# The product with the values in one stretch: second tile alone, or halves in the second and third

**Profile.** The page is one execution under the profiler, slowest core; times in us unless marked ns, Lnnn a source line. Parts: engine busy times, 40 slices in busy tenths (PEclk is TensorE's granted clock), DMA queues, the critical chain, the costliest instruction groups (busy, mean ns, idle before and its releaser), DMA issues.

```text
span 1543.3 us, 25490 instructions
## 1 busy us (share of the span) xinstructions
PE 1471.5 (95%) x8970; PEld 1159.9 (75%) x8970; DVE 1025.9 (66%) x2472; ACT 763.2 (49%) x1632; POOL 295.8 (19%) x331
## 2 busy tenths in 40 slices
PE   6899999989999799999999999998999999999998
PEld 6898988875666566666666666665889999999997
DVE  6777763665658666866766676675577667676763
ACT  4566662435555466566666666665353222222221
POOL 0000001260551605000000000021234233333321
PEclk9999999998999999999999999999999999999999
DMA  9423104023552200100000000001006645555341
GB/s 348 155 67 107 49 1 164 1 110 129 170 155 92 69 2 29 35 12 1 30 7 19 12 1 28 1 1 33 28 4 138 140 116 125 121 120 127 86 103 58
DMA packets 78182, 115.58 MB, mean 75 GB/s; under 512 B 7447, under 2 KB 51813, under 8 KB 77797
## 3 DMA queue, kind: packets, MB, share of 16 engines
q1 hardware_dynamic: 74981, 105.50, 24.0%
q0 software_dynamic: 3072, 8.39, 1.7%
HBM read 95.00 MB, written 18.87 MB: 74 GB/s over the span
## 4 chain that ended last, share of the span: by engine, by line
PE 60%; DVE 3%; ACT 2%; issue 2%; DVEq 0%; ACTq 0%
PE PS L67 13%; PE PS L68 12%; PE PS L69 12%; PE PS L2593 7%; PE PS L2605 6%; PE PS L2581 5%; PE PS L2620 3%; ACT c_pr L2689 1%; DVE c_sm L2798 1%; DVE c_c L2773 0%; DVE c_pr L2807 0%; PE PS L1902 0%; DVE X L1132 0%; DVE c_u L2811 0%; ACT c_pt L2698 0%
## 5 line engine op out<-in xcount | busy, mean ns | idle before, releaser
L1975 ACT ACTIVATE d_hf<-PS,C 128x512 f32<-128x512 f32 x160 | 109.1, 690 | 266.2 <-PE PS L69 266.2
L2698 ACT ACTIVATE c_pt<-PS 100x512 f32<-100x512 f32 x256 | 138.9, 595 | 142.1 <-PE PS L2593 141.8
L945 POOL CAST d_h<-d_hf 128x512 fp32r<-128x512 f32 x160 | 127.9, 811 | 309.3 <-DVE d_hf L2057 251.7
L67 PE MATMUL PS<-d_w,d_h 128*128 128x256 f32 x640 | 183.2, 286 | 1.4 <-issue 1.4
L69 PE MATMUL PS<-d_w,d_h 128*128 128x256 f32 x640 | 181.1, 283 | 0.0
L68 PE MATMUL PS<-d_w,d_h 128*128 128x256 f32 x640 | 181.1, 283 | 0.0
L2689 ACT ACTIVATE c_pr<-c_sm,c_mn 128x400 f32<-128x400 f32 x256 | 158.4, 626 | 28.2 <-DVE c_mn L2798 28.1
L2798 DVE CUSTOM_DVE_ANT_0 c_sm<-PS,c_mw 128x400 f32<-128x400 f32 x256 | 136.0, 568 | 28.2 <-PE PS L2581 23.5
L950 DVE TENSOR_TENSOR d_h<-d_hf,d_h 128x512 fp32r<-128x512 f32 x160 | 131.8, 880 | 13.6 <-POOL d_h L945 13.6
L2593 PE MATMUL PS<-ident,c_pr 128*100 128x128 f32 x1024 | 138.6, 278 | 0.0
L2057 DVE TENSOR_TENSOR d_hf<-d_hf,d_wb 128x512 f32<-128x512 f32 x128 | 90.2, 712 | 70.9 <-ACT d_hf L1975 70.4
(11 more groups left out here) (310 smaller groups left out, 3190.7 us busy)
## 6 DMA issues: line engine op xcount, KB each, us to landing
d_wb<-wscratch SPq DMA_DIRECT2D x64, 512.0 KB, 7.5
a_cT<-ctxT SPq DMA_DIRECT2D x4, 1601.0 KB, 7.8
a_raw_nat<-ctx SPq DMA_DIRECT2D x4, 1536.0 KB
zs<-e_zero SPq DMA_DIRECT2D x2, 2944.0 KB, 22.7
ys<-e_y SPq DMA_DIRECT2D x46, 128.0 KB, 1.7
e_z<-zs SPq DMA_DIRECT2D x10, 512.0 KB, 4.2
d_w1r<-l_w SPq DMA_DIRECT2D x10, 512.0 KB, 3.7
d_w2r<-l_w SPq DMA_DIRECT2D x10, 512.0 KB, 5.0
```

Of the source, the lines that this page charges most:

```text
L67: pe.matmul(out, w[0], x[0], start=first, stop=False)
L945: i = eng.tensor_copy(mem["h"][b % 2][0][:, m, :], mem["hf"][:, m, :])
L1975: act.activation(memD["hf"][:, m, :], PS[:, m, :], ACT.Silu, bias=C[:, b1 + g * 4 + m:b1 + g * 4 + m + 1]).then_inc(DM["act"], 1)
L2698: act.activation(c_pt[u % 2][0:KW, h, :, i * P:(i + 1) * P], PS[0:KW, BT + h, :].rearrange("p (t q) -> p t q", q=P), ACT.Copy).then_inc(F[ ...
```

**Starting point.**

- median of three runs: 1542.93 us
- the profiled execution's own time: 1545.27 us
- its span in the profile: 1543.3 us
- TensorE busy: 1471.5 us (95%)
- VectorE busy: 1025.9 us (66%)
- ScalarE busy: 763.2 us (49%)
- GpSimd busy: 295.8 us (19%)
- TensorE busy from 800 to 900 us: 98.69 of 100 us
- instances of the product with the values (L2605): 551.5 to 1063.5 us
- mean granted clock: 0.987

**Task.**

```python
def _L1_xattn_ref(q, k, v, mask, Wq, Wk, Wv, Wo, bo):
    h, d = 16, 64
    scale = d ** (-0.5)
    ...
    qh = heads_split(q @ Wq)
    kh = heads_split(k @ Wk)
    vh = heads_split(v @ Wv)
    dots = jnp.einsum('bhid,bhjd->bhij', qh, kh) * scale
    dots = jnp.where(mask[:, None, :, :], mask_value, dots)
    attn = jax.nn.softmax(dots, axis=-1)
    out = jnp.einsum('bhij,bhjd->bhid', attn, vh)
    out = out.transpose(0, 2, 1, 3).reshape(b, n, h * d)
    return out @ Wo + bo
...
x = x + _L1_xattn_ref(_layernorm(x, axis=-1), ctx_1024, ctx_1024, mask_BxSxS2_bk1, ...)
```

**Change tried.** The function `attend` no longer takes a half: it does all four blocks of 100 context rows in one go, with its waits at the front and its semaphore at the end, and is called only at the second tile (`i == 1`). At the third tile TensorE has scores, turn and, in some units, layer norm's turned blocks. Instructions and operands are the same, nothing on the other engines is touched.

```diff
-            def attend(u, half):
+            def attend(u):
                 ph, p, b, pair = place(u)
-                if half == 0:
-                    pe.wait_ge(F["t_out_act"], 2 * QT * (u + 1))
-                    pe.wait_ge(F["v_out"], 4 * (ph + 1))
-                    pe.wait_ge(F["q_lo"], min(u + 3, UNITS))
-                for t in (2 * half, 2 * half + 1):
+                pe.wait_ge(F["t_out_act"], 2 * QT * (u + 1))
+                pe.wait_ge(F["v_out"], 4 * (ph + 1))
+                pe.wait_ge(F["q_lo"], min(u + 3, UNITS))
+                for t in range(4):
                     for h in range(2):
                         last = pe.matmul(PS[h * DH:(h + 1) * DH, BU, :],
                                          c_v[ph % 2][0:KW, t, p * P + h * DH:p * P + (h + 1) * DH],
                                          c_pt[u % 2][0:KW, h, t, :], start=t == 0, stop=t == 3, skip_group_check=True)
-                if half == 1:
-                    last.then_inc(F["u"], 1)
+                last.then_inc(F["u"], 1)
...
-                        if 1 <= u <= UNITS:
-                            attend(u - 1, i - 1)
+                        if i == 1 and 1 <= u <= UNITS:
+                            attend(u - 1)
```

**Predicted.** TensorE was taken to set the pace in the third sublayer's attention. Stalls of 11 us (context units), 8 us (split units) and 14 us (others) made 33 us, taken as 30 us for overlap: 1573 us, range 1556 to 1584 us.

**After the run.** New time over old: 1.0364, so slower.

The kernel after takes 1596.61 us (1594.74 to 1604.51, eight runs) against 1542.26 us before (1538.99 to 1546.19, eight runs). The ratio is 1.0364, with a 95% interval of 1.0342 to 1.0387: slower by 54 us, where 31 us were forecast, and outside the forecast range. The profiled execution has a span of 1593.3 us against 1543.3 us; its mean granted clock is 0.981 against 0.987.

A forecast was written before the change was run, and what follows sets the result against it.

The forecast's parts named there:

- the product costs the same in one stretch: TensorE, third sublayer's attention: the product with the values costs the same either way, one half holding the chain for 1.87 us.
- the queries would wait for c_u's bank: Fourth tile: scores 1.87 us later delay exponentials, normalising and c_u's low half, which frees the bank the queries write.
- slacks of about 1.0 us in a plain unit, 0.4 us with a weight split and none with a context: Time to spare before the queries stall: about 1.0 us without a split, 0.42 us with one; context units already stall.
- Plain units: Units without a split, counted among some 17 others: slack about 1.0 us, new stall 0.8 us each, 14 us together.
- Six units with a split: Six further units that split a weight: a new stall of about 1.4 us each, 8 us together.
- Six units with a context: Six units that load a context and already stall: waits grow by the whole 1.87 us each, 11 us together.
- some 17 other units would lose 0.8 us each: Units outside the six with a context and six with a split: 0.8 us each, 14 us together.
- the new waits would partly overlap with layer norm's: New waits may overlap with existing ones on layer norm's turned blocks, so 33 us was taken as 30 us.
- the end of the stretch would cost next to nothing: Last intervals of the third sublayer's attention: no term of their own in the 33 us sum over units.
- only waits count: TensorE in the third sublayer's attention: the loss was summed from stalls alone, 33 us, with no term for its clock.

**Why the prediction came out too low.**

**Main cause.** The third tile has become short for TensorE: 1.99 us from its scores to those of the fourth tile. Nothing was taken from the other engines. The third tile's scores start 3.6 us behind the start of the product instead of 1.9 us, so ScalarE's exponentials and VectorE's normalising, which work on these scores, come later in the unit. TensorE reaches the keys and queries of the fourth tile almost as early as before. Whatever stands behind those exponentials in ScalarE's and VectorE's lists comes too late, and TensorE stalls. The proof is in both directions. With TensorE's new order kept and side work put ahead (the copy of the product, c_u, out of its bank, the splits of weights and contexts, layer norm's two halves), the kernel took 1550.7 us instead of 1596.6. With TensorE's order of before and only ScalarE's copy of c_u put later, it took 1569.2 us. Below, a unit's time is that from its copy of c_u to the next one's, 31 intervals in all.

**That the product costs the same in one stretch: nearly right.** It took 3.58 us, two halves twice 1.87 us, so it was even 0.16 us shorter. With the whole product at the third tile instead the kernel took 1540.7 us, ratio to before 0.9996 (0.998 to 1.0011).

**That the queries would wait for c_u's bank, with slacks of about 1.0 us in a plain unit, 0.4 us with a weight split and none with a context: right as a mechanism.** The wait for c_u at the queries grew from 8.4 to 30.2 us. With three of the product's four blocks at the second tile and one at the third, which moves 0.93 us instead of 1.87 us, a plain unit kept its 16.05 us, so the slack is real. By kind of unit:

- Plain units, 0.8 us each forecast: eight became longer by 0.80 to 0.95 us, 6.9 us together.
- Six units with a split, 1.4 us each and 8 us together forecast: 11.1 us. Three lost 1.45 to 1.48 us. Two with a larger weight lost 1.72 and 1.74 us. The one with two splits lost 3.22 us; it had waited for c_u for 1.43 us before already, so it had no slack, and its clock fell.
- Six units with a context, 1.87 us each and 11 us together forecast: 12.4 us. That the sum is so near is partly luck. The seven waits of 8.4 us on c_u before were not all in such units: four were, three were in others, and the remaining two context units waited for layer norm's turned blocks (ZT). Of the 12.4 us, 9.0 are idle time, and 3.4 are busy time, most of it where the clock was lower.

**That some 17 other units would lose 0.8 us each, and that the new waits would partly overlap with layer norm's: wrong. This is the term that was mis-sized most.** Eight of the 17 are the plain ones. Eight others work on a layer norm or on the sum in front of it. They lost 14.3 us, 1.8 us each, where 6.4 us were forecast: five that had not waited before lost 1.40 to 1.47 us, the other three 1.70, 2.30 and 3.17 us. The turned blocks stand behind the same exponentials, and the keys wait for them ahead of the queries: that wait grew from 4.3 to 15.7 us, with two of its eight stalls in context units. The existing waits did not absorb the new ones but grew with them: the three before, of 2.39, 0.97 and 0.96 us, became 4.11, 2.83 and 2.83 us. With only the copy of c_u put early the kernel took 1571.4 us, with 16.2 us of waits on ZT left, so this is a branch of its own; with layer norm's halves put ahead too, none was left.

**That the end of the stretch would cost next to nothing: wrong.** The sum counts 29 units. 28 are told above, so it has at most 0.8 us for the last three intervals, and these became 6.7 us longer. The interval between the copies of c_u in the 29th and 30th units went from 15.34 to 21.27 us. VectorE's normalising, two instructions, took 4.72 us there instead of 0.77 while GpSimd was splitting weights for the next sublayer. Before the change the same meeting cost less: two pairs took 1.57 and 2.48 us, and TensorE waited 0.61 us. After it TensorE waited 2.97 us.

**That only waits count: wrong.** The prediction had no term for TensorE's clock. After each of seven stalls of 1.99 to 4.11 us the granted clock was at its lower level, 0.50 (1.2 GHz), for several microseconds; in the kernel before this happened twice. TensorE was busy for 501.9 us instead of 491.8 us with the same matmuls, 10 us more, and 9.2 us of that lie in the seven intervals with a lower clock. By the Trainium skill, "TensorE: Matmul & The Clock Gate", section "What's actually happening", the clock has two levels, 1.2 and 2.4 GHz, set by how busy TensorE has been of late. The trace shows both levels: at the lower one matmuls of 128x512 start 0.42 us apart, otherwise 0.23 us.

Together: 41 us of added idle time (waits on c_u 21.8, on ZT 11.4, on c_mn 7.2, the rest small) and 10 us of added busy time make the 51 us by which the stretch grew. The losses by kind of unit above hold both. The forecast had 33 us of waits, reduced to 30 us for an overlap that did not come.

**What to carry to other kernels.**

When one engine's work is moved within a loop, write down for each later result that it waits for how long the chain runs from the last thing that moved, and compare it with the engine's own time to that point. Do it for every kind of iteration and every result: an existing wait on the same chain grows by the whole amount, it absorbs nothing, and freeing one gate lets the next show. To the sum of the stalls add the clock: of twelve stalls of 1.99 us and more, seven were followed here by a stretch at half clock. The busy time added was 10 us, a quarter of the 41 us of added idle time.

**What the runs showed of the hardware.**

VectorE's normalising (a scale by a pointer, 128x400 f32, in place) has a median of 427 ns; beside GpSimd's splits of weights, two subtractions of 128x1024 f32 that took 2.37 and 2.48 us, the longest took 2516 ns. Rows of the kernel after:

```profile
1076.38 2.37 POOL L1832 TENSOR_TENSOR d_w<-d_w1r,d_w 128x1024 fp32r<-128x1024 f32 x1
...
1076.69 4.72 DVE L2805 TENSOR_SCALAR c_pr<-c_pr,c_rl 128x400 f32<-128x400 f32 x2
...
1078.71 2.48 POOL L1835 TENSOR_TENSOR d_w<-d_w2r,d_w 128x1024 fp32r<-128x1024 f32 x1
```

The pair of VectorE ends at 1081.41, with the end of GpSimd's second subtraction at 1081.19. With ScalarE's late copy the pair beside GpSimd's subtractions took 4.38 us, with the side work moved ahead 5.11 us. By the Trainium skill, "GPSIMD Engine Reference", section "1. Specifications", GpSimd shares its interfaces to SBUF with VectorE, and contention comes with VectorE's instructions in a 2-port mode or with two inputs from SBUF. These rows agree that the two meet, VectorE's pair being about as long as GpSimd's; which of the two conditions held, they don't show.

A fallen clock does not follow from the length of a stall alone. In the kernel after, five stalls of 2.12 to 2.83 us left the mean clock of their interval at 1.00, while one of 1.99 us was followed by 0.50. In the run with ScalarE's late copy TensorE was idle for 4.04 us in the 29th interval, with a mean granted clock of 1.00 over it; in the kernel after, 3.61 us of idle time there went with 0.84. What else decides it was not tried. Nor was it tried to take away the last 9 us of the run with the side work moved ahead. They lie mostly where VectorE meets GpSimd and in the fifth interval, where VectorE's sum and statistics still stood in front of the normalising; both causes were read from the timeline and not tested by a run.
